# Four first-layer blocks as three products of rounded parts, at new places in the order

**Profile.** The page is one execution under the profiler, slowest core; times in us unless marked ns, Lnnn a source line. Parts: engine busy times, 40 slices in busy tenths (PEclk is TensorE's granted clock), DMA queues, the critical chain, the costliest instruction groups (busy, mean ns, idle before and its releaser), DMA issues.

```text
span 682.0 us, 11727 instructions
## 1 busy us (share of the span) xinstructions
PE 665.9 (98%) x3234; PEld 485.1 (71%) x3234; DVE 548.0 (80%) x1523; ACT 454.2 (67%) x1448; POOL 489.0 (72%) x427
## 2 busy tenths in 40 slices
PE   4899999999999999999999999999999999999998
PEld 1466767677877767777787777777787777777783
DVE  3698899889679898989769898989759898989910
ACT  1575868686377867687466867777557776768812
POOL 6799898878677878878667788868848554656710
PEclk9999999999999999999999999999999999999999
DMA  4523231303014120303012030302103020210000
GB/s 93 165 63 115 67 109 42 102 18 93 5 54 131 55 81 18 94 4 105 8 31 81 7 103 6 104 9 81 31 7 102 4 93 15 77 30 1 1 1 0
DMA packets 35975, 37.64 MB, mean 55 GB/s; under 512 B 17949, under 2 KB 21149, under 8 KB 35910
## 3 DMA queue, kind: packets, MB, share of 16 engines
q1 hardware_dynamic: 30790, 35.58, 16.6%
q0 software_dynamic: 5120, 1.32, 2.2%
HBM read 9.75 MB, written 0.00 MB: 14 GB/s over the span
## 4 chain that ended last, share of the span: by engine, by line
PE 88%; POOL 8%; issue 2%; DVE 0%; ACT 0%; DMA 0%; POOLq 0%; ACTq 0%; DVEq 0%
PE ps L866 61%; PE ps L828 13%; PE ps L843 5%; POOL emb_first L393 5%; PE ps L837 5%; POOL acc L428 2%; PE ps L936 1%; PE ps L970 1%; PE ps L797 1%; POOL emb L399 0%; PE ps L804 0%; PE ps L975 0%; DMA ids_first<-in_ids_first 0%; DVE x2t L693 0%; PE ps L812 0%
## 5 line engine op out<-in xcount | busy, mean ns | idle before, releaser
L428 POOL TENSOR_TENSOR acc<-acc,tmp_z 128x512 f32<-128x512 f32 x256 | 331.2, 1294 | 129.7 <-ACT tmp_z L543 120.3
L543 ACT ACTIVATE tmp_z<-ps,x0t 128x128 f32<-128x128 f32 x1024 | 292.7, 370 | 121.6 <-PE ps L866 120.3
L724 DVE SCALAR_TENSOR_TENSOR acc<-ps,x0t,acc 128x128 f32<-128x128 f32 x1152 | 322.7, 343 | 62.2 <-PE ps L866 60.2
L866 PE MATMUL ps<-k1h,x1h 128*128 128x512 f32 x640 | 306.0, 478 | 1.8 <-issue 1.1
L866 PE MATMUL ps<-k1l,x1h 128*128 128x512 f32 x640 | 253.1, 395 | 0.0
L866 PE MATMUL ps<-k1h,x1l 128*128 128x512 f32 x640 | 252.1, 394 | 0.0
L866 PEld LDWEIGHTS ps<-k1h,x1h 128*128 128x128 f32 x640 | 120.2, 188 | 56.7 <-DVE acc L724 24.5
L866 PEld LDWEIGHTS ps<-k1l,x1h 128*128 128x128 f32 x640 | 120.6, 188 | 40.5 <-issue 16.8
L866 PEld LDWEIGHTS ps<-k1h,x1l 128*128 128x128 f32 x640 | 120.3, 188 | 29.4
L399 POOL DMA_INDIRECT emb<-in_tables,rows_now x120 | 114.8, 957 | 20.2 <-POOL acc L428 7.9
L828 PE MATMUL ps<-p,k0w 120*128 120x512 f32 x224 | 114.0, 592 | 0.2 <-DVE p L664 0.2
(11 more groups left out here) (66 smaller groups left out, 186.2 us busy)
## 6 DMA issues: line engine op xcount, KB each, us to landing
v<-u SPq DMA_DIRECT2D x315, 80.0 KB
k1raw<-in_k SPq DMA_DIRECT2D x5, 512.0 KB, 5.6
k2w<-in_k SPq DMA_DIRECT2D x5, 512.0 KB, 5.0
diag<-x0t SPq DMA_DIRECT2D x128, 10.0 KB
emb<-in_tables,rows_now POOLq DMA_INDIRECT x120
w<-in_W_top SPq DMA_DIRECT2D x1, 768.0 KB, 4.6
emb_first<-in_tables,rows_first POOLq DMA_INDIRECT x40, 3.2
consts<-in_consts SPq DMA_DIRECT2D x1, 564.0 KB, 5.0
```

The lines of the kernel that those rows point to most:

```text
L428: nc.gpsimd.tensor_tensor(acc[:, n % 2, ACC:, :], acc[:, n % 2, ACC:, :], tmp_z[:, (adds(k) - 1) % TMP_RING, :, :], ALU.add).then_inc(s_ad ...
L543: last_ = nc.scalar.activation(out[:, r, :], ps[:, k % BLK_BANKS, r * H:(r + 1) * H], ACT.Copy, scale=x0t[:, q % 2, n, m:m + 1])
L724: nc.vector.scalar_tensor_tensor(out=out, in0=src, scalar=factor, in1=out, op0=ALU.mult, op1=ALU.add).then_inc(s_y4, 1)
L866: mm = nc.tensor.matmul(ps[:, k % BLK_BANKS, :], x_[:, q % 2, cols], w_[:, R * b:R * (b + 1), :].rearrange("p m o -> p (m o)"), start=(i = ...
```

**Starting point.**

| | before |
|---|---|
| time, median of 3 runs | 683.97 us (683.48 to 683.98) |
| profiled execution, its time / its span | 684.16 us / 682.0 us |
| TensorE matmul busy, share | 665.9 us, 98% |
| VectorE busy, share | 548.0 us, 80% |
| GpSimd busy, share | 489.0 us, 72% |
| ScalarE busy, share | 454.2 us, 67% |
| chain that ended last: TensorE | 88% |
| of it second-layer products / first-layer blocks | 61% / 13% |
| granted TensorE clock | 1.00 of full speed |

**Task.**

```python
def _L0_rec_ref(x0, k0, k1, k2):          # x0: (512, 40, 16) = (b, m, d)
    x = x0
    outputs = []
    for k in (k0, k1, k2):                # k0: (128, 40, 40); k1, k2: (128, 128, 40)
        x = jnp.einsum('bhd,bmd,ohm->bod', x, x0, k)
        outputs.append(jnp.sum(x, axis=-1))
    return jnp.concatenate(outputs, axis=1)
e = jnp.stack([tbl_0[ids[:, 0]], ...], axis=1)      # 40 fields, 16 numbers each
z = _L0_rec_ref(e, L0_rec_k0, L0_rec_k1, L0_rec_k2)
h = jnp.concatenate([z, dense_ctx], axis=1)
h = jnp.maximum(h @ W_top1 + b_top1, 0.0)           # 400 -> 512
h = jnp.maximum(h @ W_top2 + b_top2, 0.0)           # 512 -> 256
y = h @ W_top3                                      # 256 -> 1
```

**Modification.** Blocks 1 to 4 of the seven (from the second chunk on) are no longer one F32 product. ScalarE rounds the pair product to F32R (`ph`), VectorE (blocks 2 and 4) or GpSimd (blocks 1 and 3) subtracts to get the rest (`pl`), and TensorE makes three F32R products of `k0h`, `k0l`, `ph` and `pl`. The weights' parts are made once at the start. The pair products stand at slots 5, 8, 11, 14, 18, 22 and 27 instead of 5, 9, ..., 29; the rounding comes two slots behind a pair product and the rest three; TensorE's blocks stand at slots 9, 20, 21, 28, 29, 31 and 34 instead of 9, 13, ..., 33. In the first chunk the numbers differ. To make room in SBUF, `consts`, `k0_turned`, `tmp_z` and `y` share memory with other tensors, with waits for that.

```diff
 AT_U1, AT_PICK = 0, 11
-AT_PAIRS = [5 + 4 * i for i in range(K1B)]
+AT_PAIRS = [5, 8, 11, 14, 18, 22, 27]
...
-AT_PAIRS_0 = [12, 15, 18, 21, 24, 27, 30]
-MM_LAG = 4
+AT_PAIRS_0 = [12, 14, 16, 19, 22, 26, 29]
+AT_MM = [9, 20, 21, 28, 29, 31, 34]
+AT_MM_0 = [16, 24, 26, 30, 32, 34, 35]
+SPLIT_BLOCKS = (1, 2, 3, 4)
+SPLIT_BY = {1: "POOL", 2: "DVE", 3: "POOL", 4: "DVE"}
+SPLIT_RING = 4
+HIGH_AFTER, LOW_AFTER = 2, 3
...
+        consts = w1[:, :, :].rearrange("p k n -> p (k n)")[:, 0:COPIES + M + P]
+        k0_turned = w2[0:KP, :, :].rearrange("p k n -> p (k n)")[:, 0:K1B * H]
...
+        tmp_z = top[:, (N1 + N2) // P * B:].rearrange("p (i r h) -> p i r h", i=TMP_RING, r=R)
...
+        k0h = sb("k0h", [KP, len(SPLIT_BLOCKS), H], F32R)
+        k0l = sb("k0l", [KP, len(SPLIT_BLOCKS), H], F32R)
+        ph = sb("ph", [KP, SPLIT_RING, CH], F32R)
+        pl = sb("pl", [KP, SPLIT_RING, CH], F32R)
...
+        def split_no(c, i):
+
+            return (c - 1) * len(SPLIT_BLOCKS) + SPLIT_BLOCKS.index(i)
+
+        def mm_at(t, q):
+
+            return AT_MM_0 if t == q == 0 else AT_MM
...
+            def low_p(c, i):
+
+                n = split_no(c, i)
+                pool.wait_ge(s_ph, n + 1)
+                nc.gpsimd.tensor_tensor(pl[:, n % SPLIT_RING, :], p1[:, (K1B * (c % CHUNKS) + i) % P1_RING, :],
+                                        ph[:, n % SPLIT_RING, :].bitcast(F32), ALU.subtract).then_inc(s_pl[n % SPLIT_RING], 1)
+
...
+                    for i in SPLIT_BLOCKS:
+                        if SPLIT_BY[i] == "POOL" and s == pairs_at(t, q)[i] + LOW_AFTER and not (last and q == CHUNKS - 1):
+                            low_p(t * CHUNKS + q + 1, i)
...
+            def high_p(c, i):
+
+                n = split_no(c, i)
+                act.wait_ge(s_p1, c * K1B + (BASE + i + 1))
+                if n >= SPLIT_RING:
+                    old_c, old = divmod(n - SPLIT_RING, len(SPLIT_BLOCKS))
+                    act.wait_ge(s_mm1, BASE + (old_c + 1) * K1B + SPLIT_BLOCKS[old] + 1)
+                nc.scalar.copy(ph[:, n % SPLIT_RING, :], p1[:, (K1B * (c % CHUNKS) + i) % P1_RING, :]).then_inc(s_ph, 1)
...
+                            if t == 0 and k < BLOCKS:
+                                act.wait_ge(s_k1l, 4 + (adds(k) - 1) // 2)
                             out = tmp_z[:, (adds(k) - 1) % TMP_RING, :, :]
...
+                    for i in SPLIT_BLOCKS:
+                        if s == pairs_at(t, q)[i] + HIGH_AFTER and not (last and q == CHUNKS - 1):
+                            high_p(c + 1, i)
...
+            act.wait_ge(s_k0w, 1)
+            nc.scalar.copy(k0h[:, :, :], k0w[:, 1:5:1, :]).then_inc(s_k0h, 1)
             act.wait_ge(s_mm1, K1B + BASE)
...
+            def low_p(c, i):
+
+                n = split_no(c, i)
+                dve.wait_ge(s_ph, n + 1)
+                nc.vector.tensor_tensor(pl[:, n % SPLIT_RING, :], p1[:, (K1B * (c % CHUNKS) + i) % P1_RING, :],
+                                        ph[:, n % SPLIT_RING, :].bitcast(F32), ALU.subtract).then_inc(s_pl[n % SPLIT_RING], 1)
...
+                        for i in SPLIT_BLOCKS:
+                            if SPLIT_BY[i] == "DVE" and s == pairs_at(t, q)[i] + LOW_AFTER:
+                                low_p(c + 1, i)
...
             rest_k1(2)
+            dve.wait_ge(s_k0h, 1)
+            nc.vector.tensor_tensor(k0l[:, :, :], k0w[:, 1:5:1, :], k0h[:, :, :].bitcast(F32),
+                                    ALU.subtract).then_inc(s_k0l, 1)
             all_tiles(tile)
...
                 pe.wait_ge(s_p1, c * K1B + (BASE + i + 1))
-                nc.tensor.matmul(ps[:, ACC1, :], k0w[:, i, :], p1[:, (K1B * q + i) % P1_RING, :],
-                                 start=(i == 0), stop=(i == K1B - 1)).then_inc(s_mm1, 1)
+                if c > 0 and i in SPLIT_BLOCKS:
+                    n = split_no(c, i)
+                    b = SPLIT_BLOCKS.index(i)
+                    pe.wait_ge(s_k0l, 1)
+                    pe.wait_ge(s_ph, n + 1)
+                    pe.wait_ge(s_pl[n % SPLIT_RING], n // SPLIT_RING + 1)
+                    for w_, x_ in ((k0h, ph), (k0l, ph), (k0h, pl)):
+                        mm = nc.tensor.matmul(ps[:, ACC1, :], w_[:, b, :], x_[:, n % SPLIT_RING, :], start=False, stop=False)
+                else:
+                    mm = nc.tensor.matmul(ps[:, ACC1, :], k0w[:, i, :], p1[:, (K1B * q + i) % P1_RING, :],
+                                          start=(i == 0), stop=(i == K1B - 1))
+                mm.then_inc(s_mm1, 1)
...
-                            if s == pairs_at(t, q)[i] + MM_LAG:
+                            if s == mm_at(t, q)[i]:
                                 layer1(c + 1, nq, i)
```

More of the change, by code:

```diff
@@ L188, in build @@
         acc = sb("acc", [P, 2, ACC + R, H])
-        tmp_z = sb("tmp_z", [P, TMP_RING, R, H])
         x2t = sb("x2t", [P, 2, H])
@@ L198, in build @@
         k0w = sb("k0w", [KP, K1B, H])
-        k0_turned = sb("k0_turned", [KP, K1B * H])
         copies = sb("copies", [XK, COPIES], BF16)
@@ L203, in build @@
         ident_b = sb("ident_b", [P, P], BF16)
-        consts = sb("consts", [P, COPIES + M + P])
         z1 = sb("z1", [P, B])
@@ L216, in build @@
         top = k1raw[:, :, :].rearrange("p m o -> p (m o)")
+        tmp_z = top[:, (N1 + N2) // P * B:].rearrange("p (i r h) -> p i r h", i=TMP_RING, r=R)
         h1 = top[:, 0:N1 // P * B].rearrange("p (i b) -> p i b", b=B)
         h2 = top[:, N1 // P * B:(N1 + N2) // P * B].rearrange("p (i b) -> p i b", b=B)
-        y = sb("y", [1, B])
+        y = u1[0:1, :]
+        k0h = sb("k0h", [KP, len(SPLIT_BLOCKS), H], F32R)
+        k0l = sb("k0l", [KP, len(SPLIT_BLOCKS), H], F32R)
+        ph = sb("ph", [KP, SPLIT_RING, CH], F32R)
+        pl = sb("pl", [KP, SPLIT_RING, CH], F32R)
         ps = ctx.enter_context(nc.psum_tensor("ps", [P, 8, CH], F32))
@@ L271, in build @@
         s_p1 = sem("s_p1")
+        s_k0h = sem("s_k0h")
+        s_k0l = sem("s_k0l")
+        s_ph = sem("s_ph")
+        s_pl = [sem(f"s_pl{i}") for i in range(SPLIT_RING)]
         s_mm1 = sem("s_mm1")
@@ L348, in load_top @@
             def load_top():
+                sp.wait_ge(s_sel, 1)
+                sp.wait_ge(s_k0w, 1)
                 sp.dma_start(w1[:, :, :], t_["W_top1"][0:3 * P, :].rearrange("(k p) n -> p k n", p=P)
```

**Predicted.** TensorE, busy 98% of the span, was taken to bound the kernel. 0.9 us more a chunk, 13.5 us in 15 chunks, plus about 1 us at the start gave 698 us, range 679 to 706.

**After the run.** The edit cost 6.1% of the run time.

The changed kernel takes 725.5 us (median of 4 runs, 723.9 to 727.1) against 683.8 us: 1.061 times as long, 95% interval 1.060 to 1.0625. It is slower, as forecast, but by 41.8 us where 14 were forecast, and outside the range.

What follows compares the result with a forecast made beforehand.

Steps and rivals of the forecast that it cites:

- TensorE has 0.64 us a chunk less to do, which will not show: TensorE in 15 chunks: four blocks become three rounded products each, 4 x 0.16 = 0.64 us less, not expected to show.
- the 9.6 us: TensorE's whole saving from the split blocks: 0.64 us in each of 15 chunks, not expected to be seen.
- A rest from SBUF takes VectorE 0.6 us, like a pair product: VectorE's added rests, one in front of slot 18 and one behind: each estimated at 0.6 us.
- VectorE stays saturated until about slot 28: Each chunk up to slot 28: VectorE stays busy and lets TensorE get there at best 0.5 us sooner.
- the 1.4 us: TensorE behind slot 28: four blocks left (3.1 us) where two were (1.7 us), 1.4 us more a chunk.
- The 0.5 us: TensorE's arrival at slot 28: at best 0.5 us sooner a chunk, taken off the 1.4 us.
- this term: Each of 15 chunks: 1.4 - 0.5 = 0.9 us more, 13.5 us in all.
- ScalarE's roundings of 0.6 us and GpSimd's rests of 1.3 us fit in idle time: Each chunk: ScalarE's four roundings and GpSimd's two rests were expected to fit in those engines' idle time.
- About 1 us at the start: Kernel start: VectorE's rest of the weights and ScalarE's wait for the shared buffer add an estimated 1 us.
- The other side, 675 us: Rival: banks absorb VectorE's backlog, TensorE never idles, its saving arrives whole less the start, about 675 us; faster 0.20.

Runs made afterwards that it cites:

- rest from PSUM: The changed kernel with VectorE's two rests a chunk subtracting from a PSUM bank instead of the pair product in SBUF (another number results): 706.9 us, ratio 1.034.
- places alone: The changed kernel with the split taken out, all seven blocks one F32 product, new slots and shared memory kept: 700.9 us, ratio 1.0255.
- rest from PSUM, blocks in the gaps: The changed kernel with VectorE's rest from PSUM and later chunks' TensorE blocks at slots 9, 18, 19, 24, 25, 29 and 33: 688.0 us, ratio 1.0059.

**Why the time grew by 42 us, and the prediction said 14.**

Two causes of about equal size make up nine tenths of it. They were taken away one after the other, in the order below; what the first costs with the second already gone was not run.

**VectorE's rests stood still behind GpSimd: 18.6 us.** A rest, what is left of a pair product when its rounded part is subtracted, reads two tensors in SBUF. On VectorE it took 1568 ns in the mean. With one of the two read from PSUM it took 669 to 700 ns, and with that alone the time fell from 725.5 to 706.9 us (by 17.2 us from the two runs at the full granted clock). In the timeline a rest that begins while GpSimd's add is running ends 0.56 us after that add. When more GpSimd instructions follow at once, it ends behind the last of them: 3.00 us for two in a row, 4.03 us for three. The Trainium skill, page "SBUF — State Buffer", section "Who interferes with whom", states that a VectorE instruction with two SBUF inputs contends with a GpSimd instruction that reads SBUF, and section "Summary: rules for kernel authors" of that page that the second to issue fully blocks until the first finishes. The trace agrees, with 0.73 us where the add was nearly over and 1.56 us where it was not, but the rests of 3.00 and 4.03 us were held for longer than the first one. The same section of the Trainium skill on who interferes exempts an instruction with at most one SBUF input, outside the 2-port modes; the 30 rests of 669 to 700 ns agree.

The kernel before could have shown this. At the start it has VectorE instructions with both inputs in SBUF; one form took 0.36 us when GpSimd only gathered and 1.17 us beside an add (start us, duration us, the last row GpSimd's):

```profile
18.98 0.36 DVE L651 TENSOR_TENSOR parts_first<-rest_first,parts_first 128x160 bf16<-128x160 f32 x1 [0.39 <-ACT parts_first L481]
...
64.79 1.17 DVE L651 TENSOR_TENSOR parts_first<-rest_first,parts_first 128x160 bf16<-128x160 f32 x1
...
64.48 1.29 POOL L428 TENSOR_TENSOR acc<-acc,tmp_z 128x512 f32<-128x512 f32 x1
```

**TensorE's first-layer blocks stood too late: 16 to 19 us.** With only the new places and no split the kernel took 700.9 us, 17.0 more than before; putting the blocks back brought 684.9 us. With the rest from PSUM, moving TensorE's blocks from slots 9, 20, 21, 28, 29, 31 and 34 to 9, 18, 19, 24, 25, 29 and 33 took 706.9 us down to 688.0. The table shows where. It has the mean us on TensorE from the second product of one slot to that of another, over the 14 chunks from the second to the fifteenth:

| slots | before | places alone | rest from PSUM | change | rest from PSUM, blocks in the gaps |
|---|---|---|---|---|---|
| 0 to 12 | 10.23 | 10.23 | 10.22 | 10.23 | 10.24 |
| 12 to 28 | 15.79 | 15.20 | 15.82 | 17.05 | 15.82 |
| 28 to 40 | 12.99 | 14.70 | 14.39 | 14.38 | 13.02 |
| 0 to 40 | 39.01 | 40.14 | 40.43 | 41.66 | 39.08 |

Between slots 12 and 28 VectorE sets the pace: two more split blocks there cost nothing (15.82 us in both runs with the rest from PSUM). Behind slot 28, where TensorE sets it, the same two blocks cost 1.37 us (14.39 less 13.02). The rests that stand still show in the other stretch, 1.23 us a chunk (17.05 less 15.82).

What is left is 4.0 us (688.0 less 684.0). The first chunk, which has its own places, is 3.4 us longer than before in that run (44.8 against 41.4 us from its first slot to the next chunk's), and 3.7 us in the changed kernel. Without the split it was 0.8 us longer (42.3 us, with the F32 blocks back at their old slots in the later chunks), so most of it came with the split. No run took it apart further.

The prediction, point by point:

- *TensorE has 0.64 us a chunk less to do, which will not show.* Right: a split block takes 0.69 us, a plain one 0.86, and none of the 9.6 us showed. Even with both causes gone a chunk is 39.08 us against 39.03 with F32 blocks at the old slots: between slots 12 and 28, where VectorE has a rest more on each side of slot 18, TensorE is no faster (15.82 against 15.74).
- *A rest from SBUF takes VectorE 0.6 us, like a pair product.* This is the step that failed. It was an estimate from an operation with one PSUM input, and the rest took 1.57 us. That is 27 us more of VectorE's time, of which 18.6 reached the end.
- *VectorE stays saturated until about slot 28; TensorE gets there at best 0.5 us sooner, with two blocks more left, 1.4 us.* The mechanism was right, and the 1.4 us measured 1.37. The 0.5 us did not come: with the rests not waiting TensorE took as long to slot 28 as before (26.04 against 26.02 us from slot 0), in the change 1.26 us longer. So this term was 1.4 us a chunk (40.43 less 39.01), not 0.9.
- *ScalarE's roundings of 0.6 us and GpSimd's rests of 1.3 us fit in idle time.* Their sizes were right (629 ns; 1.32 us). They did fit, as the run at 688.0 us shows, if TensorE's block comes late enough. With blocks at slots 15 and 21 TensorE waited 23 us for GpSimd's rest and the gain from the places was lost (708.4 us).
- *About 1 us at the start.* TensorE's first slot came 0.7 us sooner than before (29.9 against 30.6 us), but the first chunk lost 3.7 us, which the prediction did not have.
- *The other side, 675 us, with VectorE's backlog absorbed by the banks.* It didn't come: TensorE's waits for VectorE's multiply-adds rose from 0.8 to 26.5 us.

**What to carry to other kernels.**

Before work is given to VectorE beside a busy GpSimd, look where its inputs lie. With both in SBUF its cost is not its own length alone but also that of the GpSimd instructions that it meets, up to 4.03 us for a 0.67 us instruction here. When TensorE's work is made smaller, don't move it at the same time from a stretch where another engine sets the pace to one where TensorE does. Find by slot where TensorE has slack, and put filler work there, late enough for its slowest producer. Moving all rests to GpSimd did not get around the first cause for nothing: it took 714.4 us, 7.5 more than with VectorE's rest from PSUM, and GpSimd's share of the chain of waits went from 8% to 39%.

**What the runs showed of the hardware.**

- One rest on VectorE can wait for several GpSimd instructions in a row, when each follows without a gap: six of 30 waited for two (2.98 to 3.00 us) and one for three (4.03 us).
- GpSimd was held up in turn, but less. Nine of its instructions that met a rest on VectorE took 1.55 to 1.92 us, where they otherwise take about 1.30.
- When both start within 0.1 us, the earlier start in the trace does not tell which one is held: with GpSimd's 0.02, 0.04 and 0.09 us ahead of the rest, GpSimd was held three times (1.85 to 1.92 us) and the rest took 0.67 to 0.68; with 0.08 and 0.09 us ahead, the rest was held twice (1.76 and 3.00 us).
- GpSimd's gathers did not hold a rest: one that started during a gather took 0.68 us.
